# An image and text block on one Trainium2 core: half-height matrix products, gates in two parts, and the second norm moved into the attention pipeline

## The chip, the core and the metric

The kernel is one program on one core of a Trainium2 chip. The metric is its time on the device in microseconds (us). TensorE (PE) multiplies, VectorE (DVE) and ScalarE (ACT) work element by element, GpSimd (POOL) helps, SyncE (SP) issues transfers. Every engine runs its own list in order, and they wait for one another on semaphores. All numbers are float32, whose products are two instructions each.

## The reference

16 images of 3 x 96 x 96 become 36 patch tokens each, 16 texts of 128 token numbers become 128 tokens each, all 192 wide. The 164 tokens of an image and its text form one sequence.

- Patches: concatenation with four shifted copies, norm over 3840 values, product to 192. Texts: an embedding and a position code.
- Attention, linear and causal, 12 heads of 16: `x_norm = _ln(x)`, `q, k, v` from one product with `Wqkv`, `elu + 1` on q and k, and a gate for each token and head from `silu(x @ Wb1) @ Wb2`, through tanh, cos and sigmoid. The output is the running sum of `k v (1 + gate)` times q over the running sum of k, normed by head, times `Wproj`, and added to x.
- A second norm, logits of 8 experts and a value v for each token. The two best experts of a token (192 to 768, gelu, to 192) are weighed, and a feature from a recurrence over v is added.

```
kv_gated = jnp.einsum('blhd,blhe->blhde', k_f, v_f) * (1.0 + gate)[..., None, None]
kv_states = jnp.cumsum(kv_gated, axis=1)
z_states = jnp.cumsum(k_f, axis=1)
```

## The kernel before

Tokens lie on partitions, in 24 slots of 128: three for each of 8 pairs of images (the texts of the two images, then their 36 + 36 patches). `h` holds the rows. The stages follow one another, and all engines work in each.

- *Setup and patches.* ACT issues 15 small loads, among them the attention weights, on one semaphore; SP waits for it before the patch weights.
- *Products* (`row_transpose`, `products` on PE; `rows_take`, `take_products` on ACT; `norm_rows`, `finish_products` on DVE). For each pair DVE norms three slots (L1133), PE transposes them in halves of 96 columns (L738), ACT copies them to `xnT`. PE multiplies each slot by `wtok` (320 columns, L749: values and the gate's hidden layer) and `wqk` by the pair's rows, in four chunks of 96 output rows and 328 columns (L757). 192 is contracted as 96 + 96, so 14 products a pair. ACT takes each chunk twice (exp L497, relu L498), DVE joins both in `qk` (L1153). The hidden layer goes through tanh (L491), is transposed (L765), copied (L504), multiplied by `wb2` (L771), and DVE puts the 60 gate parameters into `par` (L1159). Pairs 0 to 5 run in a loop of two pairs a trip, 6 and 7 are written out. Ahead of pair 7 ACT makes the masked queries and image keys of pair 0 (L518, L524).
- *Gates.* After all pairs: four tanh over 288 columns (L539), phase difference on DVE, sine (L543), tanh twice (L554, L556), then `gates_ready`, on which POOL's weighted values `vst` (L403) and DVE's `vimg` (L1216) depend. A change between sine, exp and tanh, and square root needs a table load.
- *Attention pipeline*, 32 steps (two of six-head halves an image) and 4 to drain, written out. A step on PE: `scores` (L816, L820) into the one set of three banks, then in even steps `spread` (L864), in odd ones `project_text` (L873), in every fourth `project_images` (L880), and `head_sums` (L853), then `outputs` of the step before (L839, L844). DVE masks the scores (L1187), ACT copies the rest (L549), and the next scores wait for both. DVE takes reciprocals (L1225), norms outputs, adds the residual to `h` and takes the statistics of each slot (L1252, L1254). The first scores of a pair wait for its masked queries and image keys, which ACT makes in the odd steps behind `deviations` (L572).
- *Second norm*, after the pipeline. One square root and reciprocal for all slots (L601, L1282); then for each pair DVE norms three slots into `x2` (L1290), SP stores them to `x2_rows` (L328), PE transposes (L910), ACT copies (L607), PE multiplies by `gw` (9 columns, L918, L919), DVE copies the logits to `lg` (L1297). `x2` has two buffers, so pair i waits for the store of pair i-2, and SP issues the stores behind the load of `w1` (L319), itself behind the last projection. `best` finds the two largest of 8 for 18 slots (L1303, L1306), later for the last 6.
- *Dispatch and experts.* DVE works out places and lists (L1321 to L1417; `where` at L1386), PE runs `keep_clock` products meanwhile, then 48 tiles of 128 tokens go through their experts: L985 (full height, 128 rows), L989 (64 rows, in both halves of the array) and L1011.

`scores_done`, `masked`, `qk_done`, `tok_taken` and the like are counted semaphores; all orders are written by hand.

## Time and profile before

| | us |
|---|---|
| median of 3 runs | 661.57 (658.05 to 662.12) |
| profiled execution, its own time | 662.21 |
| its span, first to last instruction | 660.4 |
| PE busy | 543.9 (82%) |
| DVE busy | 374.4 (57%) |
| ACT busy | 290.5 (44%) |
| POOL busy | 143.6 (22%) |
| mean granted clock of TensorE | 0.902 |

One execution is profiled. The clock is given as a share of 2.4 GHz; 0.50 is 1.2 GHz. Busy is the time in which an engine has at least one instruction under way, so a busy PE may be a slow one. In brackets behind an instruction stands how long its engine was idle before it, and what ended that.

### The profile page before, as it was taken

How to read it: one execution, taken by the hardware profiler on the slowest of the kernel's cores; microseconds unless marked ns; L12 is line 12 of the kernel's file. 1: busy time of each engine (PE TensorE's matmuls, PEld its weight loads, DVE VectorE, ACT ScalarE, POOL GpSimd, SP SyncE). 2: the span in 40 equal slices, each digit the busy share in tenths (PEclk: the TensorE clock that was granted, in tenths of full speed). 3: DMA queues.
4: the chain of work that ended last, by engine and by line, in shares of the span. 5: the costliest groups of instructions: out<-in, count | busy, mean ns of one | idle time of the engine just before them, and what ended most of it. 6: DMA issues, size and time to landing. Idle time of an engine off the chain costs nothing.

```text
span 660.4 us, 12643 instructions
## 1 busy us (share of the span) xinstructions
PE 543.9 (82%) x4042; PEld 456.9 (69%) x4043; DVE 374.4 (57%) x1083; ACT 290.5 (44%) x704; POOL 143.6 (22%) x132
## 2 busy tenths in 40 slices
PE   0999988999966888888468796999999999999900
PEld 0978965555634666666367475999999999999900
DVE  3396894444444677877525882554566345455416
ACT  0011215575774444443122101776677666776600
POOL 0032521101000000000000002334344444443240
PEclk9996997999985999999755696999999999999965
DMA  7730000000000000002952001011112111111166
GB/s 197 307 161 1 0 1 0 1 0 0 0 1 0 2 1 2 2 2 104 377 214 71 0 1 31 26 48 42 42 47 41 48 42 42 47 42 42 31 180 199
DMA packets 21879, 39.59 MB, mean 60 GB/s; under 512 B 5790, under 2 KB 18852, under 8 KB 21280
## 3 DMA queue, kind: packets, MB, share of 16 engines
q1 hardware_dynamic: 15364, 28.08, 12.4%
q0 software_dynamic: 4608, 9.44, 4.9%
q10 hardware_dynamic: 1870, 1.61, 1.1%
q8 instruction: 19, 0.31, 0.2%
q14 instruction: 18, 0.15, 0.1%
HBM read 29.99 MB, written 9.11 MB: 59 GB/s over the span
## 4 chain that ended last, share of the span: by engine, by line
PE 62%; DVE 17%; ACT 6%; issue 6%; DMA 5%; ACTq 1%; POOL 1%; DVEq 0%; SPq 0%; POOLq 0%
PE bank L1011 16%; PE scores_ps L985 5%; PE bank L985 5%; PE bank L749 5%; DVE arena L1187 4%; PE scores_ps L989 3%; PE bank L989 3%; PE scores_ps L816 3%; PE scores_ps L757 3%; PE bank L663 2%; DMA x_rows<-vx 2%; DVE h L1600 2%; PE bank L966 2%; DVE rows L1068 2%; PE bank L688 2%
## 5 line engine op out<-in xcount | busy, mean ns | idle before, releaser
L1011 PE MATMUL bank<-arena,vx 128*128 x576 | 106.2, 334 | 0.0
L1011 PEld LDWEIGHTS bank<-arena,vx 128*128 128x128 f32 x576 | 92.3, 190 | 5.7
L620 ACT ACTIVATE arena<-arena 128x1158 f32 x48 | 56.0, 1169 | 60.5 <-ACT vx L632 34.4
L413 POOL DMA_INDIRECT rows<-x_rows,place_c x48 | 46.9, 977 | 128.1 <-DVE place_c L1417 113.8
L424 POOL DMA_INDIRECT planes<-place_a,place_c x48 | 47.8, 995 | 119.7 <-ACT place_a L650 119.7
L1590 DVE TENSOR_TENSOR place_a<-bank,place_a 128x192 f32<-128x192 f32 x48 | 17.2, 358 | 79.4 <-PE bank L1011 65.2
L632 ACT ACTIVATE vx<-scores_ps,arena 128x128 f32<-128x128 f32 x144 | 39.8, 375 | 25.5 <-PE scores_ps L989 25.2
L632 ACT ACTIVATE vx<-bank,arena 128x128 f32<-128x128 f32 x144 | 39.8, 375 | 15.7 <-PE bank L989 15.7
L816 PE MATMUL scores_ps<-rows,arena 32*128 32x256 f32 x192 | 24.7, 458 | 20.4 <-ACT arena L549 12.8
L1187 DVE TENSOR_TENSOR arena<-scores_ps,cst 128x876 f32<-128x876 f32 x32 | 34.2, 1069 | 10.9 <-PE scores_ps L820 9.1
L985 PE MATMUL scores_ps<-vx,arena 128*128 128x128 f32 x288 | 37.3, 281 | 0.0
L985 PE MATMUL bank<-vx,arena 128*128 128x128 f32 x288 | 36.1, 275 | 0.0
L985 PEld LDWEIGHTS scores_ps<-vx,arena 128*128 128x128 f32 x288 | 35.3, 198 | 0.0
L985 PEld LDWEIGHTS bank<-vx,arena 128*128 128x128 f32 x288 | 34.1, 192 | 0.0
L749 PE MATMUL bank<-place_c,arena 96*128 96x320 f32 x96 | 31.4, 467 | 1.4 <-DVE arena L1147 1.0
L378 POOL TENSOR_TENSOR rows<-rows,cst 108x1152 f32<-108x1152 f32 x8 | 19.7, 2473 | 57.6 <-ACT rows L451 57.6
L549 ACT ACTIVATE arena<-scores_ps 128x384 f32<-128x384 f32 x32 | 15.7, 491 | 36.6 <-DVE arena L1187 36.6
L451 ACT ACTIVATE rows<-arena 108x1152 f32<-108x1152 f32 x8 | 9.2, 1162 | 50.8 <-DMA arena<-in_xwin_dram 26.8
L816 PEld LDWEIGHTS scores_ps<-rows,arena 32*128 32x128 f32 x192 | 11.3, 198 | 28.1 <-issue 14.4
L1153 DVE SCALAR_TENSOR_TENSOR arena<-arena 96x328 f32 (+1 forms) x32 | 15.9, 497 | 25.8 <-ACT arena L498 25.8
L403 POOL TENSOR_TENSOR rows<-vx,place_a 128x360 f32<-128x360 f32 x8 | 6.3, 799 | 108.3 <-PE bank L844 82.2
L1225 DVE RECIPROCAL arena<-arena 64x164 f32<-64x164 f32 x16 | 18.7, 1170 | 18.2 <-ACT arena L572 18.2
(298 smaller groups left out, 1183.8 us busy)
## 6 DMA issues: line engine op xcount, KB each, us to landing
arena<-in_w_dram SPq DMA_DIRECT2D x1, 4632.0 KB, 15.0
arena<-in_w_dram SPq DMA_DIRECT2D x1, 4608.0 KB, 13.9
arena<-in_xwin_dram SPq DMA_DIRECT2D x1, 3888.0 KB
arena<-in_wpatch_dram SPq DMA_DIRECT2D x5, 729.0 KB
arena<-planes SPq DMA_DIRECT2D x4, 768.0 KB, 9.4
x_rows<-vx SPq DMA_DIRECT2D x8, 288.0 KB, 2.3
out_dram<-h SPq DMA_DIRECT2D x2, 768.0 KB
cst<-in_consts_dram SPq DMA_DIRECT2D x1, 1045.5 KB, 5.7
```

The lines of the kernel that those rows point to most:

```text
L378: P.tensor_tensor(xsq[:, g % 2], xsq[:, g % 2], C("mult", KP).unsqueeze(2).to_broadcast([KP, NK, 128]), ALU.mult).then_inc(s["squares_weig ...
L413: pool.indirect_dma_start(out=xg[:, t % AHEAD, :], out_offset=None, in_=x2_rows, in_offset=bass.IndirectOffsetOnAxis(ap=from_row[:, t:t + ...
L424: pool.indirect_dma_start(out=planes, out_offset=bass.IndirectOffsetOnAxis(ap=to_row[:, t:t + 1].bitcast(U32), axis=0), in_=y2[:, t % 4, : ...
L620: A.activation(w1s[:, w, :], w1[:, ds(e * W1C, W1C)], ACT.Copy).then_inc(s["w1_copied"], 1)
L632: ins = A.activation(hT[:, w, 128 * c:128 * (c + 1)], bank[1 + 2 * w + c % 2][:, 128 * (c // 2):128 * (c // 2 + 1)], ACT.Gelu_apprx_tanh, ...
L749: last = nc.tensor.matmul(bank[b][:, 0:TW], lhsT, wtok[:, f, :], start=f == 0, stop=f == 1)
L757: last = nc.tensor.matmul(bank[2 + c % 2][0:DH, 0:PC], wqk[:, f, DH * c:DH * (c + 1)], xnT[:, w, f, :], start=f == 0, stop=f == 1)
L816: nc.tensor.matmul(bank[r][:, 0:2 * NT], qk[at, 2 + f, q * L + NI:(q + 1) * L], qm[at, w, f, b].rearrange("p k n -> p (k n)"), start=True, ...
L985: nc.tensor.matmul(bank[1 + 2 * w + c % 2][:, 128 * (c // 2):128 * (c // 2 + 1)], w1s[:, w, 128 * c:128 * (c + 1)], xgT[:, w, 0:128], star ...
L989: last = nc.tensor.matmul(bank[1 + 2 * w + c % 2][:, 128 * (c // 2):128 * (c // 2 + 1)], w1s[lo:lo + 64, w, col:col + 128], xgT[lo:lo + 64 ...
L1011: last = nc.tensor.matmul(bank[5 + w][:, 0:D], hT[:, w, 128 * c:128 * (c + 1)], w2[:, c, ds(e0 * D, D)], start=c == 0, stop=c == FC - 1)
L1187: V.tensor_tensor(S[:, n % 2, :, 0:wide], scores_ps[:, :].rearrange("p (r n) -> p r n", r=STRIPS)[:, :, 0:wide], C("mask").unsqueeze(1).to ...
```

## The change

- The contraction of 192 is 128 + 64, and the last 64 rows are held twice, in partitions 0-63 and 64-127 (`fold`, doubled columns of `xn`). Query and key outputs are three chunks of 128: q 0-127, k 0-127, and q and k 128-191 together, which DVE splits into planes 1 and 3 of `qk`. Products of 64 rows (`late`) are issued in couples, one in each half of the array: two slots, two chunks, then the third of each. 6 full and 6 half products a pair instead of 14. All pairs are written out, in another order. POOL fills the unused halves of planes 1 and 3 with zeros.
- The gates are computed for pairs 0 to 5 (part 0) around pair 7's products, and for pairs 6 and 7 (part 1) in the first steps of the pipeline.
- Second norm: for each pair `token_deviations` (ACT, square root), `token_scales` (DVE), `token_norm` (now ACT), `token_transposes` and `logits` (PE), `token_copy` (ACT) and `take_logits` (DVE) run in steps 9 to 46 of the pipeline, in groups of two slots or one, in spare columns of banks 6 and 7. `x2` moves to the arena `rows`, `lg`, `m8` and `ix` to the tail of `arena1`. SP stores pairs 0 to 5 before the load of `w2`, pairs 6 and 7 behind that of `w1`; the write of `where` waits for all stores. The first search for the best stands in step 40.

```diff
-        xn = carve("attn", 128, 6 * D).rearrange("p (u s n) -> p u s n", u=2, s=3)
-        xnT = carve("attn", DH, 4 * PC).rearrange("p (u h n) -> p u h n", u=2, h=2)
-        ek = carve("attn", DH, 2 * PC).rearrange("p (u n) -> p u n", u=2)
-        rk = carve("attn", DH, 2 * PC).rearrange("p (u n) -> p u n", u=2)
+        xn = carve("attn", 128, 6 * 256).rearrange("p (u s n) -> p u s n", u=2, s=3)
+        xnT = carve("attn", 128, 4 * PC).rearrange("p (u h n) -> p u h n", u=2, h=2)
+        ek = carve("attn", 128, 2 * PC).rearrange("p (u n) -> p u n", u=2)
+        rk = carve("attn", 128, 2 * PC).rearrange("p (u n) -> p u n", u=2)
...
+        x2 = carve_r(128, 6 * D).rearrange("p (u s n) -> p u s n", u=2, s=3)
+        x2T = carve_r(DH + 1, 512).rearrange("p (u n) -> p u n", u=2)
+        qm = carve_r(128, 2 * 2 * 2 * 2 * NT).rearrange("p (w f s k n) -> p w f s k n", w=2, f=2, s=2, k=2)
...
+            def store_rows(i):
+                sp.wait_ge(s["x2_ready"], 3 * (i + 1))
+                sp.dma_start(x2d[:, 3 * i:3 * i + 3, :], x2[:, i % 2]).then_inc(s[f"x2_stored{i % 2}"], 16)
+
+            for i in range(PAIRS - 2):
+                store_rows(i)
...
-            for w in range(2):
-                sp.sem_inc(s[f"x2_stored{w}"], 16)
-            x2d = x2_rows.rearrange("(s p) n -> p s n", p=128)
-            with sp.Fori(0, PAIRS // 2) as it:
-                for w in range(2):
-                    i = it * 2 + w
-                    sp.wait_ge(s["x2_ready"], i + 1)
-                    sp.dma_start(x2d[:, ds(3 * i, 3), :], x2[:, w]).then_inc(s[f"x2_stored{w}"], 16)
+            for i in range(PAIRS - 2, PAIRS):
+                store_rows(i)
...
+            pool.wait_ge(s["weff_ready"], 1)
+            P.memset(qk[64:128, 1, :], 0.0).then_inc(s["spare_cleared"], 1)
+            pool.wait_ge(s["spare_cleared"], 1)
...
+                pool.wait_ge(s["gates_ready"], 1 if i < PAIRS - 2 else 2)
...
+            def gate_amplitudes(part):
+                act.wait_ge(s["par_taken"], 1 + (EARLY, SLOTS)[part])
+                at = GATES[part]
+                for k in range(4):
+                    last = A.activation(gt[:, k, at], pv[:, at, k], ACT.Tanh, scale=0.5 if k % 2 == 0 else 1.0)
+                last.then_inc(s["gate_tanh"], 1)
+
+            def gate_phases(part):
+                act.wait_ge(s["phase_ready"], part + 1)
+                A.activation(gt[:, 3, GATES[part]], gt[:, 1, GATES[part]], ACT.Sin, scale=HALF_PI).then_inc(s["sin_ready"], 1)
+
+            def gate_values(part):
+                act.wait_ge(s["inter_ready"], part + 1)
+                A.activation(gt[:, 1, GATES[part]], gt[:, 0, GATES[part]], ACT.Tanh, scale=0.25).then_inc(s["inter_tanh"], 1)
+                act.wait_ge(s["inter_tanh"], part + 1)
+                A.activation(gt[:, 2, GATES[part]], gt[:, 1, GATES[part]], ACT.Tanh, scale=temp[:, 1:2]).then_inc(s["gate_ready"], 1)
+
+            def take_hidden(n):
...
+                w = i % 2
+                take_hidden(3 * i)
+                take_hidden(3 * i + 1)
+                take_turned(3 * i)
+                take_chunk(3 * i)
+                take_turned(3 * i + 1)
+                if not final:
+                    rows_take(i + 1, 1 - w, 0)
+                take_chunk(3 * i + 1)
+                if final:
+                    gate_values(0)
+                if not final:
+                    rows_take(i + 1, 1 - w, 1)
+                take_hidden(3 * i + 2)
+                if not final:
+                    rows_take(i + 1, 1 - w, 2)
+                take_chunk(3 * i + 2)
+                take_turned(3 * i + 2)
 
             for k in range(3):
...
+            gate_amplitudes(0)
...
-            take_products(PAIRS - 1, 1, final=True)
...
+            gate_phases(0)
+            take_products(PAIRS - 1, final=True)
+            gate_amplitudes(1)
...
+            def token_deviations(i):
+                act.wait_ge(s["stats2_ready"], 3 * (i + 1))
+                A.activation(ln[:, 0, 3 * i:3 * i + 3], mv[:, 3 * i:3 * i + 3, 1], ACT.Sqrt, bias=eps_t[:, :]).then_inc(s["sd2_ready"], 1)
+
+            def token_norm(i, k):
+                n = 3 * i + k
+                act.wait_ge(s["scale2_ready"], i + 1)
+                if i >= 2 and k == 0:
+                    act.wait_ge(s[f"x2_stored{i % 2}"], 16 * (i // 2))
+                    act.wait_ge(s["x2T_psum"], 2 * i - 2)
+                A.activation(x2[:, i % 2, k], h[:, n, :], ACT.Identity, scale=ln[:, 1, n:n + 1], bias=ln[:, 2, n:n + 1]).then_inc(s["x2_ready"], 1)
+
+            def token_copy(g):
+                act.wait_ge(s["x2T_psum"], g + 1)
+                if g >= 1:
+                    act.wait_ge(s["logit_psum"], g)
+                wide = 256 * (2 - g % 2)
+                A.activation(x2T[0:DH, :, :].rearrange("p u n -> p (u n)")[:, 0:wide], bank[6][0:DH, 0:wide], ACT.Copy).then_inc(s["x2T_taken"], 1)
...
+                    if step >= 14:
...
+                        token_copy(m - 7)
...
+                    if step % 4 == 0 and 12 <= step < 12 + 4 * PAIRS:
+                        token_norm(step // 4 - 3, 2)
...
+                    if step == 1:
+                        gate_values(1)
...
+                    if step % 4 == 1 and 9 <= step < 9 + 4 * PAIRS:
+                        token_deviations(step // 4 - 2)
...
+                    if step % 4 == 3 and 11 <= step < 11 + 4 * PAIRS:
+                        for j in range(2):
+                            token_norm(step // 4 - 2, j)
...
+            def token_product(n, late):
...
+                f, at = (0, slice(0, 128)) if late is None else (1, slice(64 * late, 64 * late + 64))
+                lhsT = xnT[at, w, f, k * L + NI:(k + 1) * L] if k < 2 else ximg[at, w, f, :]
+                ins = nc.tensor.matmul(bank[4 + n % 2][:, 0:TW], lhsT, wtok[at, f, :], start=late is None, stop=late is not None)
+                if late is not None:
+                    ins.then_inc(s["tok_psum"], 1)
...
+            def qk_product(m, late):
...
+                ins = nc.tensor.matmul(bank[2 + m % 2][:, 0:PC], wqk[at, f, 128 * c:128 * (c + 1)], xnT[at, w, f, :],
+                                       start=late is None, stop=late is not None)
+                if late is not None:
+                    ins.then_inc(s["qk_psum"], 1)
...
+            for i in range(PAIRS):
+                n, m = 3 * i, 3 * i
+                token_product(n, None)
+                token_product(n + 1, None)
+                if i >= 1:
+                    hidden_transpose(n - 1)
+                token_product(n, 0)
+                token_product(n + 1, 1)
+                qk_product(m, None)
+                qk_product(m + 1, None)
+                if i >= 1:
+                    gate_product(n - 1)
+                hidden_transpose(n)
+                qk_product(m, 0)
+                qk_product(m + 1, 1)
+                hidden_transpose(n + 1)
+                if i + 1 < PAIRS:
+                    row_transpose(i + 1, 1 - i % 2, 0)
+                gate_product(n)
+                token_product(n + 2, None)
+                if i + 1 < PAIRS:
+                    row_transpose(i + 1, 1 - i % 2, 1)
+                gate_product(n + 1)
+                qk_product(m + 2, None)
+                if i + 1 < PAIRS:
+                    row_transpose(i + 1, 1 - i % 2, 2)
+                token_product(n + 2, 0)
+                qk_product(m + 2, 1)
+            hidden_transpose(SLOTS - 1)
+            gate_product(SLOTS - 1)
 
...
+            def token_transposes(g):
+                pe.wait_ge(s["dev_ready"], min(g + 6, B))
+                if g >= 1:
+                    pe.wait_ge(s["x2T_taken"], g)
+                for j in range(2 - g % 2):
+                    n = 3 * (g // 2) + 2 * (g % 2) + j
+                    pe.wait_ge(s["x2_ready"], n + 1)
+                    for f in range(2):
+                        last = nc.tensor.transpose(bank[6][0:DH, 256 * j + 128 * f:256 * j + 128 * (f + 1)],
+                                                   x2[:, g // 2 % 2, n % 3, DH * f:DH * (f + 1)], C("ident"))
+                last.then_inc(s["x2T_psum"], 1)
+
+            def logits(g):
+                pe.wait_ge(s["x2T_taken"], g + 1)
+                pe.wait_ge(s["text_res"], min(g + 5, B))
+                if g >= 1:
+                    pe.wait_ge(s["logit_taken"], g)
+                for j in range(2 - g % 2):
+                    at = bank[7][:, D + (NE + 1) * j:D + (NE + 1) * (j + 1)]
+                    nc.tensor.matmul(at, x2T[0:DH, j, 0:128], gw[0:DH, 0, :], start=True, stop=False)
+                    last = nc.tensor.matmul(at, x2T[0:DH + 1, j, 128:256], gw[0:DH + 1, 1, :], start=False, stop=True)
+                last.then_inc(s["logit_psum"], 1)
+
+            for step in range(UNITS + 14):
                 m = step // 2
                 if step < UNITS:
                     scores(step)
                 if step % 2 == 0:
                     if 0 <= m - 2 < B:
                         spread(m - 2)
+                    if step >= 14:
+                        token_transposes(m - 7)
                 else:
+                    if step >= 15:
+                        logits(m - 7)
                     if 0 <= m - 2 < B:
                         project_text(m - 2)
-                    if step % 4 == 3 and step >= 7:
+                    if step % 4 == 3 and 7 <= step < 7 + 4 * PAIRS:
                         project_images(step // 4 - 1)
                     if 0 <= m - 1 < B:
                         head_sums(m - 1)
...
+                    V.tensor_scalar(xn[:, w, k, 0:128], h[:, n, 0:128], mv[:, n:n + 1, 0], ln[:, 4, n:n + 1], ALU.subtract, ALU.mult)
+                    V.tensor_scalar(xn[:, w, k, 128:256].rearrange("p (u n) -> p u n", u=2), h[:, n, 128:D].unsqueeze(1).to_broadcast([128, 2, 64]),
+                                    mv[:, n:n + 1, 0], ln[:, 4, n:n + 1], ALU.subtract, ALU.mult).then_inc(s["xn_ready"], 1)
...
+            def qk_finish(m):
+                i, c = m // 3, m % 3
+                dve.wait_ge(s["qk_taken"], 2 + m + 1)
+                parts = ([(slice(0, 128), slice(0, 128), 0)], [(slice(0, 128), slice(0, 128), 2)],
+                         [(slice(0, 64), slice(0, 64), 1), (slice(0, 64), slice(64, 128), 3)])[c]
+                for to, frm, at in parts:
+                    last = V.scalar_tensor_tensor(qk[to, at, i * PC:(i + 1) * PC], ek[frm, m % 2, :], 1.0, rk[frm, m % 2, :], ALU.min, ALU.add)
...
+            for i in range(PAIRS):
+                if i == PAIRS - 1:
+                    phase_differences(0)
+                take_values(3 * i)
+                if i >= 1:
+                    gate_take(3 * i - 1)
+                take_values(3 * i + 1)
+                if i + 1 < PAIRS:
+                    norm_rows(i + 1, 1 - i % 2)
+                if i == PAIRS - 1:
+                    interferences(0)
+                qk_finish(3 * i)
+                gate_take(3 * i)
+                qk_finish(3 * i + 1)
+                gate_take(3 * i + 1)
+                take_values(3 * i + 2)
+                qk_finish(3 * i + 2)
+            gate_take(SLOTS - 1)
+
...
+            gate_factors(0)
...
+            def token_scales(i):
+                at = slice(3 * i, 3 * i + 3)
+                dve.wait_ge(s["stats2_ready"], 3 * (i + 1))
+                dve.wait_ge(s["sd2_ready"], i + 1)
+                ch.done(V.reciprocal(ln[:, 1, at], ln[:, 0, at]))
+                ch.sync()
+                V.scalar_tensor_tensor(ln[:, 2, at], mv[:, at, 0], -1.0, ln[:, 1, at], ALU.mult, ALU.mult).then_inc(s["scale2_ready"], 1)
+
+            def take_logits(g):
+                n, count = 3 * (g // 2) + 2 * (g % 2), 2 - g % 2
+                dve.wait_ge(s["logit_psum"], g + 1)
+                V.tensor_copy(lg[:, n:n + count, :].rearrange("p s e -> p (s e)"),
+                              bank[7][:, D:D + (NE + 1) * count]).then_inc(s["logit_taken"], 1)
...
+            phase_differences(1)
...
+                if step == 1:
+                    interferences(1)
+                if step == 2:
+                    gate_factors(1)
...
+                    if step >= 16:
+                        take_logits(m - 8)
+                    if step % 4 == 2 and 10 <= step < 10 + 4 * PAIRS:
+                        token_scales(step // 4 - 2)
...
+                if step == UNITS + 8:
+                    dve.wait_ge(s["logit_taken"], 12)
+                    best(0, EARLY)
...
+            for w in range(2):
+                dve.wait_ge(s[f"x2_stored{w}"], 8 * PAIRS)
...
+    late = np.concatenate([np.arange(128, D)] * 2)
+    fold = lambda w: np.stack([w[0:128], w[late]], 1)
+    wqkv = f["L0_attn_Wqkv"]
+    arr["wattn"] = fold(np.concatenate([wqkv[:, ways], wqkv[:, 2 * D:], f["L0_attn_Wb1"]], 1))
+    arr["lnwb"] = np.concatenate([fold(f["L0_attn_ln_w"]), fold(f["L0_attn_ln_b"])], 1)
```

## Rows read from the trace of the kernel before

**Rows 1.** the page's slices: the clock that was granted to TensorE, 40 slices of 16.5 us

```profile
PEclk9996997999985999999755696999999999999965
```

**Rows 2.** stages: length; busy PE, PEld, DVE, ACT, POOL; clock, DMA share, GB/s

```profile
102.00:190.00 88.00, 81.41 (x337) 50.87 (x336) 38.98 (x122) 54.02 (x156) 10.31 (x8) 0.97 0.00 0
190.00:218.00 28.00, 16.50 (x145) 11.70 (x148) 13.91 (x30) 14.20 (x25) 1.69 (x3) 0.57 0.00 1
218.00:308.00 90.00, 75.91 (x966) 58.30 (x963) 69.21 (x144) 40.99 (x90) 4.66 (x6) 1.00 0.01 2
308.00:323.00 15.00, 9.89 (x84) 7.49 (x78) 7.44 (x18) 2.96 (x7) 0.00 (x0) 0.89 0.89 360
323.00:366.00 43.00, 28.83 (x145) 27.48 (x144) 17.92 (x114) 10.72 (x26) 0.00 (x0) 0.54 0.47 168
```

**Rows 3.** chain of work in order of time, products stage (start, length, work)

```profile
170.27 2.34 PE bank L749 x8
...
180.42 2.21 PE bank L749 x8
```

**Rows 4.** timeline around the last pair (start, length, engine, line, work)

```profile
180.68 0.71 ACT L518 ACTIVATE rows<-arena,cst 96x512 f32<-96x512 f32 x1
...
182.52 0.61 ACT L491 ACTIVATE arena<-bank,ln 128x128 f32<-128x128 f32 x2
...
190.39 0.71 PE L816 MATMUL scores_ps<-rows,arena 32*128 32x256 f32 x6
```

**Rows 5.** timeline of the gates, 190 to 218 us

```profile
191.39 2.52 ACT L539 ACTIVATE place_a<-place_a 128x288 f32<-128x288 f32 x4 [0.75 <-DVE place_a L1159]
193.93 1.28 ACT L543 ACT_TABLE_LOAD   x1
...
195.22 0.44 ACT L543 ACTIVATE place_a<-place_a 128x288 f32<-128x288 f32 x1
...
197.04 1.23 PE L816 MATMUL scores_ps<-rows,arena 32*128 32x256 f32 x6 [5.67 <-ACT arena L549]
...
217.69 0.71 PE L816 MATMUL scores_ps<-rows,arena 32*128 32x256 f32 x6
```

**Rows 6.** timeline of the steady pipeline, first scores of three steps

```profile
252.46 0.71 PE L816 MATMUL scores_ps<-rows,arena 32*128 32x256 f32 x6 [0.94 <-ACT arena L549]
...
256.91 0.71 PE L816 MATMUL scores_ps<-rows,arena 32*128 32x256 f32 x6 [0.85 <-ACT rows L518]
...
259.68 0.71 PE L816 MATMUL scores_ps<-rows,arena 32*128 32x256 f32 x6 [0.19 <-ACT arena L549]
```

**Rows 7.** second norm and logits: timeline, and one line by windows

```profile
323.09 0.33 SPq L319 DMA_DIRECT2D arena<-in_w_dram  x1
...
339.47 0.98 DVE L1290 TENSOR_SCALAR vx<-h,mv,ln 128x192 f32 x3 [6.94 <-DMA x_rows<-vx]
...
340.00:350.00 10.00, 9.41 (x49) 9.24 (x50) 4.23 (x19) 3.04 (x8) 0.00 (x0) 0.50 0.29 91
...
357.22 1.31 DVE L1303 MAX8 arena<-arena 128x8 f32<-128x8 f32 x18
...
365.91 0.51 DVE L1303 MAX8 arena<-arena 128x8 f32<-128x8 f32 x6
```

**Rows 8.** timeline of TensorE in the expert stage, one tile

```profile
416.57 1.50 PE L985 MATMUL scores_ps<-vx,arena 128*128 128x128 f32 x12
418.00 0.94 PE L989 MATMUL scores_ps<-vx,arena 64*128 64x128 f32 x12
418.87 2.22 PE L1011 MATMUL bank<-arena,vx 128*128 x12
```

**Rows 9.** windows of 2 us in which the clock fell and rose

```profile
192.00:194.00 2.00, 0.00 (x0) 0.00 (x0) 0.06 (x1) 1.98 (x5) 0.00 (x0) 0.84 0.00 0
...
216.00:218.00 2.00, 2.00 (x24) 1.27 (x25) 0.86 (x3) 1.00 (x3) 0.13 (x1) 0.69 0.00 0
```

**Rows 10.** timeline of the dispatch

```profile
378.49 2.56 DVE L1386 TENSOR_TENSOR rows<-place_b,cst 128x2304 f32<-128x2304 f32 x1
```

431 lines of the change are left out of this document (146 added, 285 removed).

## Prediction

> **What bounds the kernel now.** I read the page's slices first, then a table of stages, then in each stage the rows that say what ended its waits. The slices show TensorE's (PE's) granted clock near full speed but for a few places: slices 12, 20 to 22 and 24 of 16.5 us each, counted from 0 [rows 1]. The stage table gives the lengths [rows 2]: products of the attention's first half from 102 to 190 us, PE busy 81.4 of 88; gates and first steps of the attention pipeline, 190 to 218, PE busy 16.5 of 28 at clock 0.57; the steady pipeline to 308; its drain; second norm and logits, 323 to 366, at clock 0.54. Behind them stand the dispatch and the experts, which the change leaves alone. So four stages with different limits are changed, and each has a sum of its own.
>
> In the products PE is the limit. The last pair begins 10.15 us after the one before, and a pair holds 14 matrix products of 320 or 328 columns at 0.55 us (2.21 for four, eight instructions) [rows 3], 7.7 us. The other 2.45 us are transposes, gate products and waits. Between the last product and a running pipeline lies a chain over all engines: first scores at 190.39 [rows 4], second at 197.04 after 5.67 us of idle PE, sixth at 217.69 [rows 5]. In the steady pipeline four steps (one pair of images) take 14.0 us: 217.69 and 259.68 are three pairs apart [rows 5, 6]. The step at 252.46 waited 0.94 us for the score copy of ScalarE (ACT), the one at 256.91 waited 0.85 for ACT's masked queries, the one at 259.68 only 0.19 [rows 6]: half of the steps are PE's own. In the second norm PE issues 49 instructions in 10 us at clock 0.50, six for a slot of 128 tokens, so 1.2 us a slot; before that VectorE (DVE) waited 6.94 us for a store of normed rows that stands behind the 4.6 MB weight load issued at 323.09 [rows 7].
>
> **The sum, part by part**, against the profiled execution (662.2 us, span 660.4; the median of the runs is 0.6 less, which I neglect).
>
> *Setup, +0.7.* The attention weights grow from 96 to 128 partitions with doubled rows: 528 to 704 KB and 144 to 192 KB, 0.22 MB more ahead of the semaphore on which PE's first product waits. At the rate of the load at 323.09 (4.6 MB and a few stores in 16.4 us [rows 7]) that is 0.8; I take 0.7, ends 0 and 1.2. The two fills of unused query and key rows are on GpSimd, idle there.
>
> *Products, pairs 0 to 6.* A pair will hold six full-height products, 3.3 us, and three couples of half-height ones, on rows 0-63 and 64-127. How couples run is seen in the expert stage: six full-height products of 128 columns take 1.43 us (418.00 less 416.57), six half-height ones 0.87 (418.87 less 418.00) [rows 8], a ratio of 0.61. A couple at 0.55 x 2 x 0.61 is 0.67; three are 2.0. With the 2.45 kept, 7.75. DVE writes each normed row in two instructions now, six a pair, and they stand in front of work that PE waits for; I add 0.65: 8.4 a pair. Ends 7.75, and 9.7 if couples run one after another. The first pair ran partly at half clock and took 3 us more than the second; shortened likewise, 2.4. Unrolling is in the 10.15 already, since that pair is unrolled.
>
> The expert rows show 0.87 where half of 1.43 would be 0.72, so 0.15 for going in and out of half height once [rows 8]. The Trainium skill, "TensorEngine Tiling (Array Packing)", section "Tiling Modes", says that a change of tiling mode drains the engine; by that each of the three couples would pay it alone, some 0.2 us a pair and 1.6 over all. The sum stands without it.
>
> *Pair 7, 16.5.* The early gates for six pairs are put ahead of it on ACT. The four copies that stand there already cost 1.84 us (180.68 to 182.52) [rows 4]. New are four tanh over 216 columns (2.52 us for 288, so 1.9), a sine (0.44 for 288, so 0.35) and two table loads at 1.28 [rows 5], since exp and tanh are wanted again behind the sine: 4.8. Behind these 6.6 us stand the tanh of the hidden values, for which PE waits from about 3.4 us into the pair. So 8.4 + 6.6, less 0.8 for no following rows, plus 0.5 for DVE's gate steps. That idle time is long enough for the clock to fall: PE's last scores began at 190.39, and the clock fell within 192 to 194; it rose within 216 to 218 [rows 4, 9]. About 3 us of PE work at half clock, of which 1.8 shows. The last hidden value, transposed and multiplied, gives a tail of 2.6. First scores then begin at 102.9 + 2.4 + 7 x 8.4 + 16.5 + 2.6 = 183.2 instead of 190.4: **-7.2**.
>
> The table load began at 193.93 with 1.28 us and the sine started 0.01 behind it [rows 5]. The Trainium skill, "ScalarE: Activation LUTs", section "What ACT_TABLE_LOAD costs", adds a drain to each switch, 2.66 us in all; by that pair 7 would be 2.8 longer. The sum goes by the row.
>
> *Start of the pipeline.* First to sixth scores took 27.3 us. The early gates are ready before the first scores, so the second need only mask and copy (3.6 instead of 6.65); the third waits for DVE's image values, 4.6 instead of 6.55; third to sixth stays 14.1, with the square-root table load in it. 22.3, less 0.8 for a clock that fell earlier and can rise earlier: 21.5, **-5.8**. Ends 15 (a steady pace) and 27.
>
> *Steady pipeline, steps 14 to 31.* Added on PE: half of 1.2 at full clock, so 0.58 a slot (0.15 for two transposes, 0.43 for two products of 9 columns), and 0.19 for each new group behind a wait, as before the step at 259.68. Even steps get transposes: of two slots where PE idled 0.94 (nothing), of one slot elsewhere, 0.34. Odd steps get logits: one slot 0.62; two slots 1.05, and these stand in front of the head sums, on which ACT's deviation and behind it the masked queries hang, so they are paid in full. Five times 1.05, four times 0.62, four times 0.34: **+9.1**. ACT's copies and norms (2.5 us a pair) and DVE's 0.7 fit in: over 90 us ACT is busy 41.0 and DVE 69.2 [rows 2]. Ends +4 (waits absorb half) and +25 (PE's 2.4, ACT's 2.5 and DVE's 0.7 a pair all in line, 5.6 x 4.5).
>
> *Drain and second norm.* From the last projection (w1 goes out right behind it, 323.09) to the search over the last logits (365.91) are 42.8 us [rows 7]. Ten of 24 slots stay behind that projection, in groups of 1, 2, 1, 2, 1 and more hidden before; each is transposes, copy and products in series: 1.3 or 2.2 us at full clock (8.3 over all), 2.1 or 3.3 at half (12.9). The search over the first 18 slots (3.85 us, from 357.22 [rows 7]) stands on DVE between two groups and costs 1.4 or 0.3: 9.7 or 13.2. I take the middle, 11.5, as the clock was at 0.89 over the old drain [rows 2]: **-31.3**, and +0.5 for what the steps before that projection get. Dispatch, experts and end: 0, they begin earlier and do the same.
>
> Sum: -7.2 - 5.8 + 9.1 + 0.5 - 31.3 = -34.7, so 627.5, **627**.
>
> **Rivals.** *Couples in series:* 1.3 us x 8, 637; rows 8 speak against. *The pipeline pays more:* all engines in line, +25 instead of +9: 643. For it: the step at 256.91 is already a chain PE, ACT, PE; against: the free time of ACT and DVE. *The last stores come late:* SP issues w1 before the rows of the last two pairs, and the placing of tokens, 12.6 us behind the last logits (378.49 [rows 10]), now waits for them. w2 leaves at about 307, w1 at 318; at 15 us each they end at 337, the stores at 338, placing at 343. It binds only if transfers slip by 5 us; with 5 more, 632. *Better:* the clock holds in pair 7, the pipeline starts at its steady pace, and waits swallow half of the additions: 615. *The other side:* the clock falls in pair 7 and does not come back, because the pipeline is now thinned with transposes and 9-column products. The second norm speaks for it: PE busy 9.4 of 10 us and clock 0.50 all the same [rows 7]. A pair then costs 28 instead of 16 us; from 3 pairs at half clock on the change is a loss, with all seven 710. Against: with the old steps the clock rose before 218 and was 1.00 over the next 90 us [rows 2, 9].
>
> **Chances.** Forecast 0.58, couples in series 0.07, more paid 0.14, late stores 0.05, better 0.12, clock lost 0.04. The ends of the products (-5, +10), of the start (6 either way) and of the pipeline (-5, +16) make the range 613 to 644. Faster by over 1% (about what a measurement can tell from no change) 0.95, within 0.02, slower 0.03.
>
> **What would show it.** Right: pairs 8.4 us apart, half-height products overlapping, 5 to 7 us of idle PE in pair 7 and half clock behind it, a four-step period of 14.0 until step 14 and about 16 after, 10 to 13 us from the last projection to the last logits, a dispatch of the same length. Wrong: a period over 17 us, a clock of 0.5 past the first pairs of the pipeline, or a wait of DVE for the stored rows.

## The result and the profile after

The changed kernel takes 634.33 us (median of 4 runs, 632.57 to 638.06), the kernel before 661.85 in runs beside it: a ratio of 0.961, interval 0.956 to 0.966, so 4% faster. In another set of runs (e9 below) it was 636.2 against 660.3, 0.963 (0.960 to 0.965). The profiled execution took 632.57 us, its span is 630.7; before 660.4. I forecast 627, range 613 to 644. One of the six runs of e11 below (630.28 us, at clock 0.930 where the others have 0.942 to 0.947) is left out of its median and ratio.

First the page's slices, now of 15.8 us each:

```profile
PEclk9997997999966999999965989999999999999965
```

The low clock of before [rows 1] is still there at the seam behind the products and in the drain. Then the stages (length; busy PE, PEld, DVE, ACT, POOL; clock, DMA share, GB/s), answering to [rows 2]:

```profile
101.00:186.00 85.00, 70.08 (x307) 38.14 (x305) 50.47 (x152) 51.40 (x148) 11.07 (x8) 0.94 0.00 1
186.00:214.00 28.00, 21.69 (x216) 15.50 (x218) 17.21 (x41) 14.90 (x30) 2.36 (x3) 0.70 0.00 1
214.00:302.00 88.00, 78.18 (x958) 62.02 (x959) 65.49 (x150) 48.06 (x112) 4.00 (x5) 1.00 0.06 19
302.00:323.00 21.00, 14.74 (x124) 12.02 (x118) 9.35 (x31) 7.67 (x19) 0.00 (x0) 0.84 0.54 217
323.00:337.00 14.00, 8.43 (x40) 6.84 (x40) 6.90 (x81) 5.21 (x10) 0.00 (x0) 0.62 1.04 430
```

The stage of 43 us in which before did the second norm [rows 2] has shrunk to the last row, 14. In the products PE is less busy than before (82% against 93%). A part of that is the wait in pair 7, shown below, but in a single pair ahead of it the busy share has fallen too, from 97% (9.70 of 10.04 us, the pair before that begins at 170.22) to 90% (8.39 of 9.32). That is the first sign that PE alone isn't the limit there any more. Timeline of TensorE in the products, first rows of one pair and the begin of the next, and the window of one period:

```profile
138.50 0.53 PE L799 MATMUL bank<-place_c,arena 64*128 64x320 f32 x1
138.51 0.54 PE L809 MATMUL bank<-arena,place_c 64*128 64x328 f32 x1
...
139.26 0.81 PE L799 MATMUL bank<-place_c,arena 128*128 128x320 f32 x2
...
140.51 0.78 PE L799 MATMUL bank<-place_c,arena 128*128 128x320 f32 x2 [0.45 <-DVE arena L1213]
...
148.58 0.81 PE L799 MATMUL bank<-place_c,arena 128*128 128x320 f32 x2
```

```profile
136.07:145.39 9.32, 8.39 (x41) 4.67 (x41) 6.33 (x21) 5.42 (x19) 1.59 (x1) 1.00 0.00 0
```

The two half-height products of a couple (rows with 64*128) begin within 0.01 us of each other, and after 0.76 us the next work begins. Pairs begin at 139.26 and 148.58, 9.32 us apart; PE is busy for 8.39 of them and waits 0.93, of which 0.45 stand at the second token product. Pair 7:

```profile
173.47 1.28 ACT L506 ACT_TABLE_LOAD   x1
174.76 0.38 ACT L506 ACTIVATE place_a<-place_a 128x216 f32<-128x216 f32 x1
175.16 1.28 ACT L517 ACT_TABLE_LOAD   x1
176.46 0.62 ACT L517 ACTIVATE arena<-bank,ln 128x128 f32<-128x128 f32 x2
...
177.53 0.47 PE L817 MATMUL bank<-cst,arena 128*128 128x128 f32 x1 [5.96 <-DVE arena L1213]
```

The two switches of ACT's table around the sine (L506) cost 1.28 each, and PE waits 5.96 us behind them. Starts of the pipeline's steps, where L870 stands for L816 of [rows 4 to 6]:

```profile
186.00 0.94 PE L870 MATMUL scores_ps<-rows,arena 32*128 32x256 f32 x6
189.27 1.23 PE L870 MATMUL scores_ps<-rows,arena 32*128 32x256 f32 x6 [1.78 <-ACT arena L585]
...
207.04 0.71 PE L870 MATMUL scores_ps<-rows,arena 32*128 32x256 f32 x6
...
241.80 0.71 PE L870 MATMUL scores_ps<-rows,arena 32*128 32x256 f32 x6 [0.50 <-ACT arena L585]
247.14 0.71 PE L870 MATMUL scores_ps<-rows,arena 32*128 32x256 f32 x6 [0.85 <-ACT rows L560]
249.91 0.71 PE L870 MATMUL scores_ps<-rows,arena 32*128 32x256 f32 x6
253.42 0.71 PE L870 MATMUL scores_ps<-rows,arena 32*128 32x256 f32 x6
...
302.36 0.71 PE L870 MATMUL scores_ps<-rows,arena 32*128 32x256 f32 x6
```

First to sixth scores take 21.04 us. Step 15 with two slots' logits (241.80 to 247.14) takes 5.34 us where its like took 4.45 [rows 6]; step 16 still takes 2.77; step 17 with one slot's logits 3.51. Last the drain and the second norm's end (timeline: PE, DVE), which answer to [rows 7] and [rows 10]:

```profile
311.09 0.36 PE L959 MATMUL bank<-gw,rows 96*128 96x9 f32 x2 [1.09 <-DVE arena L1324]
...
317.50 0.57 PE L959 MATMUL bank<-gw,rows 96*128 96x9 f32 x2 [1.71 <-DVE arena L1324]
...
320.62 1.49 PE L937 MATMUL bank<-wp,rows 128*128 128x192 f32 x4
...
327.62 1.31 DVE L1330 MAX8 arena<-arena 128x8 f32<-128x8 f32 x18
...
331.86 0.57 PE L959 MATMUL bank<-gw,rows 96*128 96x9 f32 x2 [1.46 <-DVE arena L1324]
...
335.96 0.49 DVE L1330 MAX8 arena<-arena 128x8 f32<-128x8 f32 x6
...
348.51 2.56 DVE L1439 TENSOR_TENSOR rows<-place_b,cst 128x2304 f32<-128x2304 f32 x1
```

The last projection ends at 322.1 (320.62 and 1.49), the search over the last logits begins at 335.96. The placing of tokens follows 12.55 us behind it, as before (12.58), so no store was waited for. Twice in the drain (311.09 and 317.50) the logits (L959) wait for VectorE, with projections behind them.

Forecast beside profile, in the order of time:

| stage | forecast | profile after |
|---|---|---|
| first token product begins | 102.9 | 100.42 |
| first pair | 10.8 | 10.87 (111.29) |
| pairs 1 to 6 | 6 x 8.4 = 50.4 | 6 x 9.32 = 55.94 (167.23) |
| pair 7 to the first scores | 19.1 | 18.77 (186.00) |
| first to sixth scores | 21.5 | 21.04 |
| sixth scores to those of step 31 (before 89.96) | 99.1 | 95.32 |
| from there to the last projection's end (before 15.4) | 15.9 | 19.8 |
| from there to the last search (before 42.8) | 11.5 | 13.8 |
| from there to the end of the span (before 294.5) | 294.5 | 294.7 |

### The profile page after: what moved, and what is told of

Same layout as the page of the kernel before. It is cut to its first block, busy times and chain, and to the rows that moved or that the text cites. A ratio compares the mean times of both kernels' runs of the same rounds, so it can differ in the third digit from the quotient of the medians.

```text
span 630.7 us, 12110 instructions
## 1 busy us (share of the span) xinstructions
PE 525.1 (83%) x4006; PEld 435.3 (69%) x4007; DVE 373.2 (59%) x1095; ACT 295.0 (47%) x718; POOL 148.2 (24%) x134
## 4 chain that ended last, share of the span: by engine, by line
PE 65%; DVE 18%; ACT 5%; issue 5%; DMA 3%; ACTq 1%; POOL 1%; SPq 0%; DVEq 0%; POOLq 0%
PE bank L1054 16%; PE scores_ps L1028 5%; PE bank L1028 5%; PE bank L1032 3%; PE scores_ps L1032 3%; PE bank L799 3%; PE bank L713 3%; DVE arena L1255 3%; PE scores_ps L870 2%; PE bank L738 2%; DVE h L1651 2%; PE bank L1009 2%; PE bank L930 2%; DVE rows L1111 2%; DMA arena<-planes 1%
## 5 line engine op out<-in xcount | busy, mean ns | idle before, releaser
L682 ACT ACTIVATE vx<-bank,arena 128x128 f32<-128x128 f32 x144 | 39.7, 374 | 15.8 <-PE bank L1032 15.8
L870 PE MATMUL scores_ps<-rows,arena 32*128 32x256 f32 x192 | 24.6, 455 | 14.3 <-ACT rows L560 7.7
L799 PE MATMUL bank<-place_c,arena 128*128 128x320 f32 (+1 forms) x96 | 33.2, 509 | 3.2 <-DVE arena L1213 3.2
L1606 DVE COPY vx<-scores_ps 64x128 f32<-64x128 f32 x96 | 28.2, 294 | 1.4
L1604 DVE COPY vx<-scores_ps 128x128 f32<-128x128 f32 x48 | 14.0, 292 | 24.4 <-issue 17.1
## 6 DMA issues: line engine op xcount, KB each, us to landing
arena<-in_w_dram SPq DMA_DIRECT2D x1, 4608.0 KB, 13.8
```

Source lines behind the costliest of these rows:

```text
L682: ins = A.activation(hT[:, w, 128 * c:128 * (c + 1)], bank[1 + 2 * w + c % 2][:, 128 * (c // 2):128 * (c // 2 + 1)], ACT.Gelu_apprx_tanh, ...
L799: ins = nc.tensor.matmul(bank[4 + n % 2][:, 0:TW], lhsT, wtok[at, f, :], start=late is None, stop=late is not None)
L870: nc.tensor.matmul(bank[r][:, 0:2 * NT], qk[at, 2 + c, q * L + NI:(q + 1) * L], qm[at, w, c, b].rearrange("p k n -> p (k n)"), start=True, ...
L1606: last = V.tensor_copy(xgT[lo:lo + 64, j % 2, 128:256], bank[0][64:128, 128:256])
```

## The experiments

Each is the changed kernel with one edit. Ratios are to the kernel before. Since the clock at the seam differs from run to run, I compare stages first, times second; e9 is the changed kernel once more, as a second sample of each stage.

**e1: no couples.**

```diff
-                f, at = (0, slice(0, 128)) if late is None else (1, slice(64 * late, 64 * late + 64))
+                f, at = (0, slice(0, 128)) if late is None else (1, slice(0, 64))
```

(the same line in `token_product` and `qk_product`)

> All products by the 64 doubled features run on rows 0 to 63, so no couple can overlap; same results. My theory (couples overlap and PE sets the pair): a couple goes from about 0.78 us to 1.1 or more, three a pair, so the pair period goes from 9.32 to about 10.3, the time up by 7 to 9 us. Rival (the pair is set by waits on VectorE, PE has slack): period below 9.7, time up by less than 3 us.

640.58 us, ratio 0.970 (0.966 to 0.974). Timeline of one couple, and the window of one period, of e1:

```profile
131.85 0.80 PE L799 MATMUL bank<-place_c,arena 64*128 64x320 f32 x2
132.50 0.71 PE L809 MATMUL scores_ps<-arena,place_c 64*128 64x328 f32 x2
133.14 1.50 PE L799 MATMUL bank<-place_c,arena 128*128 128x320 f32 x4
```

```profile
129.53:139.38 9.85, 9.67 (x41) 5.75 (x41) 6.30 (x20) 5.55 (x18) 1.59 (x1) 1.00 0.00 0
```

The couple takes 1.29 us (131.85 to 133.14) instead of 0.76: in the changed kernel it does overlap, and saves 0.53 each time, 1.6 us a pair. But the period rises by 0.53 only, from 9.32 to 9.85, between both expectations. The rest shows in the same row: PE is busy for 9.67 us instead of 8.39, and its waits fell from 0.93 to 0.18. With couples in series PE is nearly the limit at 9.85; with couples side by side waits for other engines count as well, at 9.32, and more than half of what the couples save turns into waiting.

**e2: GpSimd out of VectorE's way.**

```diff
+            pool.wait_ge(s["xn_ready"], 3 * PAIRS)
             for i in range(PAIRS):
-                pool.wait_ge(s["xn_ready"], 3 * i + 3)
```

> GpSimd adds the bias to the rows of all eight pairs only when the last normed rows are written, not beside each pair. Theory A (GpSimd and VectorE slow each other: VectorE's instruction at L1222 takes 1.17 us beside GpSimd's L402 and 0.5 alone, and PE's waits of 0.93 us a pair on VectorE come from it): pair period 9.32 to 8.8 to 9.0, 2 to 4 us less over the products, of which up to 2 can come back where the eight additions (12.7 us) now stand beside pair 7. Theory B (the waits come from the order on VectorE and the two banks, whoever slows it): period within 0.1 of 9.32.

635.44 us, ratio 0.967 (0.961 to 0.973). The window of one period in e2:

```profile
134.00:143.32 9.32, 8.39 (x42) 4.68 (x41) 5.66 (x20) 5.43 (x19) 0.00 (x0) 1.00 0.00 0
```

GpSimd is idle, VectorE is busy 0.67 us less (its L1222 takes 0.50 instead of 1.17), and TensorE's period is the same to the hundredth. Theory A has fallen. It doesn't follow that VectorE's speed is of no account. Timeline of the changed kernel over the end of a pair (VectorE, GpSimd, and the product of PE that waits):

```profile
144.30 0.34 DVE L1176 TENSOR_SCALAR arena<-h,mv,ln 128x128 f32<-128x128 f32 x1
...
145.84 0.49 DVE L1222 SCALAR_TENSOR_TENSOR arena<-arena 128x328 f32<-128x328 f32 x1
146.00 1.59 POOL L402 TENSOR_TENSOR h<-h,attn_bias 128x576 f32<-128x576 f32 x1 [7.73 <-DVE arena L1177]
...
146.25 0.27 DVE L1227 TENSOR_SCALAR place_a<-bank,ln 128x60 f32<-128x60 f32 x1
...
146.67 0.40 PE L822 MATMUL bank<-wb,arena 128*128 128x60 f32 x2 [0.29 <-DVE place_a L1227]
...
146.79 1.16 DVE L1222 SCALAR_TENSOR_TENSOR arena<-arena 128x328 f32<-128x328 f32 x1 [0.27 <-ACT arena L523]
```

VectorE works without a pause from 143.64 to 146.52: values, the six row writes (1.54 us from 144.30), the finish of one chunk (145.84) and L1227, behind which PE waits at 146.67. The finish that GpSimd slows comes only after that, at 146.79. So e2 quickened an instruction that stands behind PE's wait, and leaves open what the work ahead of it costs.

**e3: rows written once.** VectorE writes 192 columns in one instruction, and TensorE turns the last 64 twice:

```diff
-                for f in range(2):
-                    last = nc.tensor.transpose(bank[b][:, 128 * f:128 * (f + 1)],
-                                               xn[:, w, k, 128 * f:128 * (f + 1)], C("ident"))
+                nc.tensor.transpose(bank[b][:, 0:128], xn[:, w, k, 0:128], C("ident"))
+                for f in range(2):
+                    last = nc.tensor.matmul(bank[b][64 * f:64 * f + 64, 128:256], xn[:, w, k, 128:D], C("ident"), start=True, stop=True)
```

> VectorE writes each normed row once (192 wide), and PE turns the last 64 features twice, into both halves, by a product with the identity: VectorE loses three instructions of 0.34 us a pair, PE gets some 0.3 to 0.6 us a pair. Theory C (VectorE's doubled row work stands in front of what PE waits for): the three waits of PE on VectorE (0.45, 0.18, 0.30 us a pair) shrink by half or more and the period stays at 9.3 or falls to 8.9. Theory D (waits come from elsewhere): the waits stay, PE's extra work is paid: period 9.6 to 9.9, time up 2 to 5 us.

643.70 us, ratio 0.977 (0.974 to 0.980). The period is 10.35, PE busy 9.33 of it:

```profile
127.10:137.45 10.35, 9.33 (x51) 4.95 (x50) 6.17 (x17) 5.56 (x19) 1.41 (x2) 1.00 0.00 0
```

PE waits 1.02 us (0.93 in the changed kernel), and is busy 0.94 longer for the nine more instructions. By the waits that is theory D, but period and time lie above what both theories expected, and the timeline of e3 shows why this run can't decide between them:

```profile
137.32 1.60 DVE L1221 SCALAR_TENSOR_TENSOR arena<-arena 128x328 f32<-128x328 f32 x1 [0.25 <-ACT arena L523]
...
139.26 0.40 PE L822 MATMUL bank<-wb,arena 128*128 128x60 f32 x2 [0.57 <-DVE place_a L1226]
```

GpSimd's addition starts when VectorE has written the rows, here at 137.16 for 1.41 us, and the finish of the chunk ahead of PE's wait now runs beside it: 1.60 us where the changed kernel has 0.49. The row writes got some 0.6 us shorter (three in 0.95 instead of six in 1.6), the finish 1.1 longer, and PE's wait at L822 grew from 0.29 to 0.57. What the doubled writing, for which I had added 0.65 a pair, costs PE is so not shown. That doubling on TensorE makes PE busy for 0.94 us more is.

**e4: all gates late**, in the order of the kernel before:

```diff
             take_products(PAIRS - 2)
-            gate_amplitudes(0)
...
-            gate_phases(0)
             take_products(PAIRS - 1, final=True)
-            gate_amplitudes(1)
+            gate_amplitudes(0)
+            gate_phases(0)
             image_score_copy(0)
-            gate_phases(1)
+            gate_values(0)
```

(and VectorE's and GpSimd's parts with it; a single part over all 24 slots)

> All gates behind the last pair, as in the kernel before; all else as changed. By the terms of my prediction the early gates cost 8.1 us in pair 7 (stall, half clock, VectorE's steps) and give 5.8 at the start of the pipeline: so the time falls by 0 to 3 us, with first scores at about 178 us instead of 186.0 and 27 us instead of 21.0 from first to sixth. Rival (what the early gates save in the seam is worth more, since the clock is low there): sixth scores later than 207.0 and the time up by 2 to 6 us.

635.45 us, ratio 0.964 (0.958 to 0.970): the same as the changed kernel. Pair 7 began at 166.05 and its scores at 178.90, 12.85 us where e9 (with a like low clock behind pair 7) takes 19.83; first to sixth scores took 27.17 where e9 takes 21.91. So the early gates cost 7.0 us and give back 5.3, where I had 8.1 and 5.8; the sixth scores came at 206.07, earlier than in the changed kernel, against the rival. Of the left 1.7, the steps behind took back 1.4 (sixth scores to step 31: 96.88 against 95.47).

**e5: second norm behind the pipeline.** Row statistics, norms, transposes and logits are taken out of the steps and stand behind the last one; the weights are loaded ahead of the stores:

```diff
-                    if step >= 14:
-                        token_transposes(m - 7)
...
-                    if step >= 15:
-                        logits(m - 7)
...
+            for g in range(2 * PAIRS):
+                token_transposes(g)
+                logits(g)
```

> Row statistics, second norm, transposes and logits stand behind the last projection again (norms on ScalarE as changed, stores behind the weight loads as in the kernel before); everything ahead as changed. My theory: steps 14 to 31 go back to 14.0 us for four (sixth scores to the scores of step 31 in 90 us instead of 95.3), step 31 to the last projection in 15.4 instead of 19.8, and 35 to 43 us from the last projection to the last search instead of 13.8: 12 to 20 us more in all, about 650 us. Rival (the cost in the pipeline comes from the unrolled steps or the wider rows, not from the second norm): steps 14 to 31 stay at 95.

668.79 us, ratio 1.013 (1.009 to 1.018): 1% slower than the kernel before. Sixth scores to step 31: 90.76 us (208.06 to 298.82), so statistics, second norm and logits cost the steady steps 4.6 us and the rival falls. Step 31 to the last projection's end: 16.0 (19.8), so they cost the drain 3.8. But the chain behind took 56.90 us, not 35 to 43. The window from the last projection's end to the last search, and the first transposes in it:

```profile
314.81:371.71 56.90, 34.62 (x144) 27.46 (x144) 19.57 (x138) 21.94 (x49) 0.00 (x0) 0.50 0.33 126
```

```profile
327.54 1.06 PE L941 MATMUL bank<-cst,rows 128*96 128x128 f32 x4 [12.73 <-ACT rows L619]
```

PE waits 12.73 us at the start: VectorE takes the statistics of all 24 slots there, which the kernel before took within its pipeline, and I hadn't counted that. The other 44.2 us go to 16 groups, one after another over PE, ACT and DVE at half clock, 2.8 us a group; the kernel before had two buffers for it, this one has one. As e5 is built, the interleaving saves 43 us behind the last projection and costs 8.4 ahead of it, and without it the change would have been a loss. e5 isn't the old second norm, though: its statistics stand later and it has one buffer less.

**e6: drain with banks of its own.** From step 33 on:

```diff
-                    if step >= 15:
+                    if 15 <= step < UNITS:
                         logits(m - 7)
...
                         head_sums(m - 1)
+                    if step >= UNITS:
+                        logits(m - 7)
```

(with the logits of groups from 9 on in bank 0, the transposes from 10 on in bank 1, and the waits for a shared bank dropped there)

> From step 33 on the logits go to bank 0 and the transposes to bank 1, which the scores have left, and the logits stand behind the projections and head sums of their step. Theory (the drain got 4.4 us longer because logits wait for VectorE in front of the projections, in a bank shared with them): from the scores of step 31 to the last projection 16 to 17.5 us instead of 19.8; from there to the last search the same 13.8 or up to 1 more: 1.5 to 3.5 us less in all. Rival (the drain is a chain over all engines and half clock, whatever PE's order): within 1 us of 19.8.

635.84 us, ratio 0.963 (0.957 to 0.968). Step 31 to the last projection's end: 17.5 us (305.55 to 323.07), 2.3 less; from there to the last search 14.2, 0.3 more. The theory holds for half of the 4.4 us. (Against e9, where the two take 20.4 and 14.1, it is 2.9 less and 0.1 more.) The gain of 2 isn't seen in the time, since in this execution the scores of step 31 came at 305.55, 3.2 later than in the changed kernel's.

**e7: products for the clock.**

```diff
                     gate_product(n - 1)
+                if i == PAIRS - 1:
+                    keep_clock(bank[0], 7)
                 hidden_transpose(n)
...
                 m = step // 2
+                if step in (1, 4):
+                    pe.wait_ge(s["par_taken"], 1 + SLOTS)
+                    keep_clock(bank[7], 2 if step == 1 else 3)
```

> PE gets products with unused results where it waits: seven of 384 columns in the wait of pair 7, two ahead of the second scores, three ahead of the fifth. Theory (half clock behind the wait costs time): granted clock 1.0 from 176 us on, first scores at 183.5 to 185 instead of 186.0, sixth scores 3 to 5 us earlier than 207.0. Rival (there the pipeline's start is a chain over ScalarE and VectorE, PE's clock hides): sixth scores less than 1.5 us earlier, or later, since the fills stand in front of real work.

630.38 us, ratio 0.955 (0.949 to 0.961). Windows of e9 (the changed kernel), then of e7, behind pair 7's wait and at the pipeline's start:

```profile
176.00:186.00 10.00, 7.58 (x20) 3.46 (x20) 5.31 (x18) 5.01 (x14) 0.00 (x0) 0.50 0.01 2
186.00:208.00 22.00, 17.12 (x139) 12.13 (x142) 12.33 (x30) 11.33 (x22) 1.56 (x2) 0.50 0.00 1
```

```profile
176.00:186.00 10.00, 6.68 (x34) 3.75 (x34) 6.28 (x22) 6.07 (x18) 0.00 (x0) 0.83 0.00 1
186.00:208.00 22.00, 19.07 (x192) 12.53 (x189) 13.73 (x29) 12.49 (x23) 2.36 (x3) 0.85 0.00 1
```

The clock held through the wait, but fell near 182 and 196, for about 7 and 3 us, so the expected 1.00 from 176 on didn't come. Pair 7 to the first scores takes 17.55 us (166.72 to 184.27; e9 19.83), first to sixth scores 19.48 (21.91). The sixth scores come at 203.75, 3.3 us before those of the changed kernel's profile, as the theory had it and against the rival.

**e8: another order in the pair.**

```diff
                 token_product(n, None)
-                token_product(n + 1, None)
+                qk_product(m, None)
                 if i >= 1:
                     hidden_transpose(n - 1)
+                token_product(n + 1, None)
                 token_product(n, 0)
                 token_product(n + 1, 1)
-                qk_product(m, None)
                 qk_product(m + 1, None)
```

> In each pair the first query and key product is issued ahead of the second token product, all else the same. Theory E (the second token product waits for the bank that the last token product of the pair before left only 1.25 us earlier: 0.45 us a pair; VectorE's speed has nothing to do with it): the wait of L799 goes, period 9.32 to 8.8 to 9.0, 2.5 to 4 us less. Rival (the wait moves to the next place, the cycle over ScalarE and VectorE stays): period within 0.15 of 9.32.

635.70 us, ratio 0.963 (0.958 to 0.968). The window and the waits of one period:

```profile
136.59:145.78 9.19, 8.42 (x42) 4.67 (x41) 5.96 (x21) 5.44 (x19) 1.66 (x1) 1.00 0.00 0
```

```profile
137.92 0.40 PE L822 MATMUL bank<-wb,arena 128*128 128x60 f32 x2 [0.36 <-DVE place_a L1227]
...
140.86 0.82 PE L809 MATMUL scores_ps<-arena,place_c 128*128 128x328 f32 x2 [0.22 <-ACT arena L488]
...
144.18 0.33 PE L817 MATMUL bank<-cst,arena 128*128 128x128 f32 x1 [0.20 <-DVE arena L1213]
```

The wait of 0.45 has gone and 0.78 in other places stand for it: the rival. One order's wait isn't the cause; the pair is a ring of short hand-overs between PE, ACT and DVE, in which each waits for the one before. In the changed kernel, in e1 and in e8 PE's gate product L822 waits (0.29, 0.18 and 0.36 us) for L1227 behind the same unbroken run of VectorE, the six row writes among it. Whether a shorter run would shorten the period stays open: no experiment changed it alone.

**e9 to e12: the changed kernel again, and the gains put together.** e10 has the edits of e7 and e6, and logits in turn in banks 0 and 2, so that one can be made while the last is not yet taken. e11 adds, e12 is e11 in e8's order:

```diff
                         token_transposes(m - 7)
+                    if step >= UNITS + 4:
+                        keep_clock(bank[3], 1)
```

> The changed kernel as it is, in the same company as the next three. 634 us within 3; first token product at 100 us within 1.5, as in the other runs with the same setup, so that the 1.7 us between the two shown profiles there is no effect of the change.

> The fills of e7 and the banks of e6, the drain's logits now in turn in banks 0 and 2, so that a product need not wait until VectorE has taken the last. By the two runs alone (4 us, and 2 to 3 of the drain) 628 us; the wait of 1.46 us behind VectorE's search over 18 slots goes too: 626 to 629. Rival (the gains share one resource, the chain over ScalarE in the drain): 629 to 631.

> As e10, and one product with unused results behind each of the six last groups of transposes. Theory (logits at half clock cost some 0.8 us a two-slot group): granted clock over 0.8 from the last projection to the last search, which comes 2 to 3 us earlier than in e10. Rival (each fill stands in front of logits as long as it helps, or the clock stays low): within 1 us of e10, or later.

> As e11, with e8's order in the pairs. From e8's period (0.12 us a pair less) 0.8 us less than e11; nothing that can be measured in the time, 0.5 to 1 us in the profile.

Medians of 5 or 6 runs in one set: e9 636.20, as expected; e10 625.05, ratio 0.945 (0.943 to 0.948); e11 623.19, 0.944 (0.941 to 0.947); e12 623.76, 0.946 (0.943 to 0.948). Windows of the second norm's end in e10, then in e11:

```profile
316.00:330.00 14.00, 10.32 (x52) 8.41 (x50) 7.31 (x77) 5.60 (x11) 0.00 (x0) 0.62 1.02 436
```

```profile
316.00:330.00 14.00, 9.21 (x59) 6.51 (x58) 10.71 (x103) 5.76 (x12) 0.00 (x0) 0.86 1.01 430
```

In e10 pair 7 to the first scores takes 17.16 us, at clock 1.00 throughout, so half clock cost 2.7 there in e9 (19.83) and 1.6 in the changed kernel's first profile (18.77). From the last projection's end to the last search e10 needs 12.9 us, e11 9.7: the fills are worth 3.2 us in the profile, though the medians differ by 1.9 only, less than their spread. e10 came out 1 us below its expectation. e12's order gives 0.7 us over pairs 1 to 6 of the profile and nothing in the time, as expected. e10 to e12 beat both kernels; e10, the simplest, has most of it, 11 us below the changed kernel.

## Why the prediction was right, and where it wasn't

The sign, the size and the places hold: 29.7 us of span went (34.7 forecast). 29.0 went behind the last projection (31.3 forecast), 6.3 at the pipeline's start (5.8) and 4.4 ahead of it (7.2), against 5.4 more in the steady steps (9.1) and 4.4 more in the drain (0.5). That the sum came within 5 us of the profiled execution, 7 of the median, is partly luck: the products (5.5 too long), the drain (3.9) and the last search (2.3) stand against the setup (2.5 too short) and the steady steps (3.8).

- *Products: the term that failed.* "A couple at 0.55 x 2 x 0.61 is 0.67 ... With the 2.45 kept, 7.75 ... I add 0.65: 8.4 a pair." Measured 9.32. The waits came out in size: 0.93 us, where the forecast has 0.34 kept from before (10.04 less 9.70 busy) and 0.65 added, 0.99. What I had too small is PE's own work: 7.41 by the forecast (7.75 less the 0.34), 8.39 measured. A couple takes 0.76 and not 0.67, at about the forecast ratio (0.76 against 1.29, 0.59), since each of its products is longer; full products take 0.56 to 0.65 in this mix (142.07, 142.72, 143.28 are the starts of two in a row and of what follows), not 0.55; the rest lies in the short products between them. Six pairs made this 5.5 us.
- *The reason given for the 0.65* is neither shown nor refuted. The six row writes do stand in the run of VectorE that PE waits for [the rows under e2], and are some 0.6 us longer than the three of before; but e2 changed an instruction behind that wait, and e3 put a slower one in their place. e1 and e8 show that the waits depend on PE's own speed and don't go with the order. I had asked which engine becomes the bound for the pipeline stage, not for the products, where PE's work was cut most.
- *What the products' gain is made of* I had not separated. Pairs 1 to 6 took 64.7 us before and take 55.9. In the kernel before the pairs that end within the loop are 10.5 to 11.3 us long and the one written out 10.04 (the 10.15 in the prediction is between two pieces of the chain, not between the pair's first products), so by these rows some 4.4 of the 8.7 us would come from writing the pairs out, and the rest from the half-height products and the order. No run tests that split.
- *Couples in series* (rival) cost 4.2 us from the first token product to the first scores (e1 90.33, e9 86.12), not the 10 that I gave, since in series they take PE's waits away (0.18 us a pair are left of 0.93).
- *Setup* made up for part of it: 100.42 instead of 102.9. That is no effect of the change that these traces could show: in the twelve experiments with this setup the first token product began between 99.55 and 102.65, and in the one trace of before at 101.95 (the sum started from 102.2).
- *Pair 7* was right within 0.4 us: stall 5.96 (6.6), half clock behind it. The single table loads were 1.28 us with the sine 0.01 and the tanh 0.02 behind them; the drain that the Trainium skill ("ScalarE: Activation LUTs", "What ACT_TABLE_LOAD costs") adds to each isn't there. Half clock cost 1.6 us in this profile and 2.7 in e9 (both against e10) where I took 1.8.
- *Mode changes.* The Trainium skill ("TensorEngine Tiling (Array Packing)", "Tiling Modes") would have a drain at each change of height. Couples took 0.09 us more each than the ratio of [rows 8] gave, about the size that I had put for it; but products of full height are longer here too, and no run separates the two.
- *Early gates, right in each term and of no use in sum:* my own terms said 8.1 against 5.8, measured 7.0 against 5.3 (e4). I had not drawn them against each other in the prediction.
- *Steady steps,* 5.4 instead of 9.1: two slots' logits cost 0.89 (1.05 forecast), one slot's 0.63 (0.62), one slot's transposes nothing (0.34), and two slots' transposes gained 0.24, since the wait of 0.94 [rows 6] had room for more. The period is 15.28, not 16. One of the five times 1.05 in the sum also belongs elsewhere: the logits of step 31 stand behind its scores, in the drain, so that by my own terms 8.0 fall here and 1.6 there.
- *Drain,* 4.4 instead of 0.5: I had the logits there as free beside waits. They stand in front of the projection and themselves wait for VectorE, 1.09 and 1.71 us; e6 takes 2.3 back.
- *Last projection to last search,* 13.8 instead of 11.5: near my end for half clock (13.2). e11 with the clock at 0.86 takes 9.7, which was my end for full clock. Seven slots stood behind the last projection, as the groups in my sum have it, not the ten of its text.
- *Late stores, clock lost:* neither came. The dispatch follows at the old distance, and the clock is 1.00 from 214 to 302 us.

## What to carry to other kernels

When an engine's own work in a loop is cut, ask again who closes the loop: price the cut by the next slowest ring of hand-overs, not by the engine's busy time alone, and take the length of an instruction from rows where it stands in a like mix. When an experiment takes work out of one place, look in its trace for what moved in: in e3 a slower finish did, and hid the answer. Draw the cost and the gain of each moved piece against each other, as for the early gates, before the whole is summed. Work that needs every engine in turn is cheap between other work and dear at the end, where it ran at half clock here. A few products without use, in a bank that is free, gave 4 to 6 us in forced waits and at the pipeline's start (e7), and 3.2 us of the profile at the end (e11).
